# D's load, GpSimd's start and the last softmax tile reordered at the attention-to-recurrence border

**Trace summary.** How to read it: one execution, slowest core, us unless ns; L and a number is a source line. 1 busy time by engine, 2 the same in 40 slices (tenths; PEclk the granted TensorE clock), 3 DMA queues, 4 the chain that set the end, 5 groups by cost and what they waited for, 6 DMA issues and landing times. The chain is left out here.

```text
span 689.9 us, 12950 instructions
## 1 busy us (share of the span) xinstructions
PE 657.4 (95%) x5696; PEld 343.4 (50%) x5696; DVE 319.2 (46%) x666; ACT 95.1 (14%) x157; POOL 78.5 (11%) x93
## 2 busy tenths in 40 slices
PE   9999999999978999999998998999999999999996
PEld 4488888864535545554555322533432443243342
DVE  2796558634753577556656610111111102010797
ACT  2302012022210000000001120102001201010222
POOL 2020010000003330233123100000000000040222
PEclk9999999999998999999999998999999999999999
DMA  9960000061169231031129999989999998999953
GB/s 335 415 217 2 2 2 1 1 245 64 63 202 427 104 112 41 32 123 62 52 84 396 352 379 359 376 302 388 347 390 342 380 340 324 394 357 380 411 206 129
DMA packets 27416, 157.57 MB, mean 228 GB/s; under 512 B 3584, under 2 KB 4576, under 8 KB 13920
## 3 DMA queue, kind: packets, MB, share of 16 engines
q1 hardware_dynamic: 24192, 147.73, 56.3%
q10 hardware_dynamic: 3168, 9.01, 3.4%
HBM read 144.67 MB, written 12.06 MB: 227 GB/s over the span
## 5 line engine op out<-in xcount | busy, mean ns | idle before, releaser
L1693 PE MATMUL ps<-mem 128*32 128x512 f32 x1024 | 132.2, 598 | 1.7 <-ACT mem L583 1.7
L1579 PE MATMUL ps<-mem 128*128 128x512 f32 x256 | 114.3, 598 | 0.0
L1402 PE MATMUL ps<-mem 128*128 128x256 f32 x448 | 100.2, 382 | 0.0
L583 ACT ACTIVATE mem<-ps 128x512 f32<-128x512 f32 (+1 forms) x83 | 45.6, 560 | 395.0 <-PE ps L1360 255.5
L1402 PEld LDWEIGHTS ps<-mem 128*128 128x128 f32 x448 | 84.2, 190 | 12.3 <-issue 1.0
L1374 PE MATMUL ps<-mem 128*128 128x512 f32 x192 | 86.3, 597 | 0.0
L1240 DVE TENSOR_TENSOR mem<-ps,mem 128x512 f32<-128x512 f32 x16 | 11.1, 691 | 147.1 <-PE ps L1693 147.0
L1579 PEld LDWEIGHTS ps<-mem 128*128 128x128 f32 x256 | 47.6, 192 | 53.0 <-issue 52.6
L1796 PE MATMUL ps<-mem 128*32 128x512 f32 x512 | 65.9, 609 | 5.9 <-DMA mem<-in_L_ffn_d_w_dram 5.8
L1808 PE MATMUL ps<-mem 128*32 128x256 f32 x1024 | 65.8, 381 | 3.9 <-DMA mem<-in_L_ffn_d_w_dram 3.8
L509 POOL TENSOR_TENSOR mem<-mem 128x1 f32<-128x1 f32 (+3 forms) x26 | 18.9, 725 | 418.2 <-DVE mem L1213 199.5
(11 more groups left out here) (163 smaller groups left out, 517.9 us busy)
## 6 DMA issues: line engine op xcount, KB each, us to landing
mem<-in_L_ffn_d_w_dram SPq DMA_DIRECT2D x86, 1024.0 KB, 7.1
mem<-in_x_dram SPq DMA_DIRECT2D x2, 2048.0 KB, 19.2
mem<-in_xT_dram SPq DMA_DIRECT2D x2, 2048.0 KB, 25.3
mem<-in_WqT_dram SPq DMA_DIRECT2D x4, 1024.0 KB, 24.5
mem<-in_WoT_dram SPq DMA_DIRECT2D x1, 4096.0 KB, 12.5
mem<-in_x_dram SPq DMA_DIRECT2D x8, 512.0 KB, 3.5
mem<-in_L_ffn_agg_w_dram SPq DMA_DIRECT2D x4, 1024.0 KB, 8.4
mem<-in_L_ffn_gate_w_dram SPq DMA_DIRECT2D x1, 4096.0 KB, 20.7
```

Source lines behind the costliest of these rows:

```text
L583: return nc.scalar.activation(dst, src, ACT.Copy)
L1402: last = nc.tensor.matmul(to, w[:, k, :], xs[:, k, :], start=k == 0, stop=k == QUAD - 1)
L1579: last = nc.tensor.matmul(bank(2 + n), oT[:, g, k, :], woT[:, k, n * BANK:(n + 1) * BANK], start=(k == 0), stop=(k == KD - 1))
L1693: last = nc.tensor.matmul(bank(4 + n)[r, :], zT[:, k, r], gw[:, k, n * BANK:(n + 1) * BANK], start=(k == 0), stop=(k == KD - 1))
```

**Timings so far.**

- time, median of 3: 686.72 us (685.28 to 691.18)
- the profiled execution: time / span: 691.71 us / 689.9 us
- TensorE busy, of the span: 657.4 us (95%)
- VectorE / ScalarE / GpSimd busy: 319.2 / 95.1 / 78.5 us
- mean granted TensorE clock: 0.989

**Computes.**

```python
x = x + xattn(layernorm(x), ctx_512)      # 16 heads, causal softmax over 32 keys, out @ Wout.T
x = x + attn(layernorm(x))                # the recurrence, with the skip D:
    # Bu = einsum('btd,nd->btn', x, gamma[:, None] * B)   (re and im)
    # h_re, h_im = A_re*h_re - A_im*h_im + bu_re, A_re*h_im + A_im*h_re + bu_im
    # y  = H_re @ C_re.T - H_im @ C_im.T + D * x
x = x + ffn(layernorm(x))                 # 4 steps over the last tokens, gate = sigmoid(x @ gate_w + gate_b)
```

**Patch.** Three moves. (1) The third softmax buffer lies where `state` will be, and no longer on D, so D is loaded behind the output projection's weights and B. `state` is zeroed once the last softmax tile is transposed, with its own semaphore. (2) GpSimd's first `residual` waits for D only behind its power, ahead of the multiplication. (3) VectorE does `weights(7)` and `turned_weights(7)` ahead of `residual(0, 0)`.

```diff
@@ memory
-        soft.append(shaped(take(HEADS * SQ, R_SKIP), h=HEADS, k=SQ))
+        soft.append(shaped(take(HEADS * SQ, R_STATE), h=HEADS, k=SQ))
@@ sync
             sp.dma_start(bT, bT_d).then_inc(b_in, 16)
+            sp.wait_ge(q_read, Q_END)
+            sp.dma_start(dskip, Dskip[None, :].broadcast_to([P, D])).then_inc(dskip_loaded, 16)
             sp.wait_ge(proj_full, PROJ)
             sp.dma_start(cT, cT_d).then_inc(c_in, 16)
...
             next_x(1)
-            sp.wait_ge(pT_ready, G)
-            sp.dma_start(dskip, Dskip[None, :].broadcast_to([P, D])).then_inc(dskip_loaded, 16)
             sp.wait_ge(o_full, 2 * G)
@@ gpsimd
-            for u in state:
-                then(nc.gpsimd.memset(u, 0.0))
...
                 power_of(rstd, veps, power).then_inc(rstd_ready, 1)
                 if xd is not xd_last and g:
                     pool.wait_ge(c_read, 2 * g + 1)
+                if g == 0:
+                    pool.wait_ge(dskip_loaded, 16)
                 pool.wait_ge(x1n_ready, g + 1)
                 nc.gpsimd.tensor_tensor(xd, x1n, dskip, ALU.mult).then_inc(xd_half, 1)
...
-            pool.wait_ge(dskip_loaded, 16)
+            pool.wait_ge(pT_ready, G)
+            for u in state:
+                nc.gpsimd.memset(u, 0.0).then_inc(state_zero, 1)
             for g in range(G - 1):
                 residual(g)
@@ scalar
-            act.wait_ge(const_ready, 2)
+            act.wait_ge(state_zero, 2)
@@ vector
             shifted(7)
-            residual(0, 0)
             weights(7)
             turned_weights(7)
+            residual(0, 0)
             residual(0, 1)
```

**Estimate beforehand.** The prediction took TensorE to bound the kernel (657.4 of 689.9 us busy). Waits of 7.9 us plus 1.5 us of clock made 9.4 us, less 0.9 us for reappearing waits: 678.2 us, range 675.5 to 682.5.

**After the run.** New time over old: 0.983, so faster.

| | before | after |
|---|---|---|
| time, median (range) of 4 runs each, same chip | 688.05 us (685.28 to 691.18) | 676.04 us (674.30 to 676.93) |
| ratio, 95% interval | | 0.983 (0.9801 to 0.9859) |
| profiled execution: time / span | 691.71 / 689.9 us | 676.50 / 674.7 us |
| TensorE busy in it | 657.4 us (95%) | 651.7 us (97%) |
| mean granted clock in it | 0.989 | 0.999 |

The change makes the kernel about 11 us faster: 12.0 us by these medians, and 10.3 to 10.9 us against 30 later runs of the kernel before (medians of 686.98 and 686.35 us, in two later sessions). The profiled execution of before took longer than any of its 34 timed runs, so the two spans, 15.2 us apart, overstate it. A ratio leaves out runs over 1.5% above the fastest of their kernel; in all that follows this is one run, of 693.88 us.

A forecast was written before the change was run, and what follows sets the result against it.

The forecast's parts named there:

- The power follows the variance at once, x1n is in time: At the border, with GpSimd's D wait behind the power: x1n ready about 1.7 us after the variance, TensorE's 6.2 us wait gone.
- The new order takes the 1.7 us wait for the last softmax tile away: On VectorE at the border: moving the residual behind the softmax tile ends TensorE's 1.7 us wait for the last weighted values.
- The clock dip behind the long stop goes, about 1.5 us: TensorE's transposes behind the 6.2 us wait ran slow; without the idle stretch they and following matmuls gain about 1.5 us.
- Sum 9.4 us: Total gain at the border: 7.9 us from both TensorE waits plus 1.5 us from the clock dip.
- Less 0.9 us for waits that reappear, mostly in the weight stream: Taken off the 9.4 us sum for waits coming back, mostly in the weight stream, where DMA is over 90% busy.
- New load of D and the memsets fall where there is room: The new load of D and the two memsets were to fall where DMA and GpSimd have room; no cost given.
- The way to a slower kernel: Weight stream shifted against its loads adds 3 us in each of four steps: 12 us lost, 689.3 us; slower 0.03.

**Why the prediction was right, and where it was 2 us off.**

**The main cause.** TensorE sets the end, and it stood still 6.2 us for x1n (the normalised rows that it has to transpose next) because GpSimd's power, a 0.56 us step, waited for the load of D that only the next step needs. D was loaded last because its place was a softmax buffer's. With D early (and the softmax buffer and the zeroing of `state` moved to make room for it) the kernel took 679.3 us beside 686.4 for before; with the wait moved and D still late 680.8 beside 687.0; with both, and VectorE's order as before, 678.2. These are two cures of one wait, so their gains (7.0 and 6.2 us) don't add up: both together brought 8.7 us.

**"The power follows the variance at once, x1n is in time."** Right. The power moved from 208.75 to 200.22 us and TensorE's stop from 6.21 to 0.27 us.

**"The new order takes the 1.7 us wait for the last softmax tile away."** Right. The wait is gone after the change and back (1.6 us) when the order alone is undone, at 678.2 us against 676.0 (a difference that the intervals don't resolve). The order alone brought 1.9 us: D was still late, and TensorE still stopped 4.7 us.

**"The clock dip behind the long stop goes, about 1.5 us."** Right in kind, 0.2 us small. With seven matmuls filling the stop and nothing else changed, the stretch behind it shrank from 6.01 to 4.31 us. The granted clock of before, from 204 to 218 us (last but two column):

```profile
204.00:211.00 7.00, 0.79 (x4) 0.65 (x4) 1.41 (x2) 0.00 (x0) 1.24 (x2) 0.71 0.92 340
211.00:218.00 7.00, 7.00 (x30) 4.54 (x29) 1.85 (x3) 0.60 (x1) 4.39 (x2) 0.80 1.04 451
```

By slices of 1 us it is 0.98 from 206 to 207 us and 0.50 from 207 us on, so it fell inside the stop (204.17 to 210.38 us). The Trainium skill (TensorE: Matmul & The Clock Gate, What's actually happening) says that "the default state is throttled, and activity releases the throttle"; these rows agree. The same page (HAM oscillation — how this bites in real kernels) puts the loss at half of the throttled time. Where TensorE worked all through it this agrees: with D early alone, a mean clock of 0.76 over 7 us is 3.4 us at 1.2 GHz, and the two groups of matmuls in it took 1.6 us more than at the full clock. At the border of before it does not: the two rows above make 6.9 us at 1.2 GHz, and the loss was 1.7 us, not 3.4, as half of them lay in the stop, where TensorE had nothing to do.

**"Sum 9.4 us."** Measured between the same two points of TensorE's program, the border gave 23.50 - 14.12 = 9.4 us. That it fits so closely is in part luck: the waits gave 7.6 us and not 7.9, as 0.27 us stayed, and the clock 1.7 us and not 1.5. It is also the sum of one execution, in which D took 8.2 us to land. In the three other traces with the late load it took 5.4, 5.4 and 6.8 us, and with VectorE's order changed and 5.4 us of load the stop was 4.7 us. How long it is in most executions of before is not known.

**"Less 0.9 us for waits that reappear, mostly in the weight stream."** This is the step that failed, by sign. Nothing reappeared: TensorE's waits for the third layer's weights were 10.9 us before and 9.4 us after. Instead the gain by medians was 10.3 to 12.0 us, above the sum. In the traced pair 2.8 us of the excess are a second dip of the clock that only the execution of before had, behind a stop of 3.48 us for a weight load where after has one of 3.04 us. The traced executions of the eight kernels, one of each, fall in two groups at this load. The four with the late D all show 1.2 GHz there (stops of 2.2 to 3.5 us), the four with the early D do not (stops of 2.5 to 3.0 us). With one execution of each this is a hint and no proof, and nothing shows how D would do it. Whether the change makes such dips rarer or four runs were lucky stays open: the change with 7.7 us of extra matmuls took 9.1 us more with a clock of 0.996 in place of 0.998, but the ranges of the clock overlap.

**"New load of D and the memsets fall where there is room."** Right. The memsets took 0.77 us, 2.77 us ahead of the power. D was issued at 144.7 us and landed 16.3 us later, 39 us before the power.

**The way to a slower kernel**, more DMA waits and dips in each step of the stream, did not come.

**What to carry to other kernels.**

Look at what a short step on a side engine waits for, not only at how long it takes: a wait written once ahead of a loop holds every step of it, and here it made the last load of a stage into TensorE's longest stop. Price a stop with the slow matmuls behind it, measured against the same instructions at the full clock (6.2 us of stop cost 7.9). Where one wait has two cures, test each alone before adding their gains, and trust the sum of the rows until a row shows where something is lost.

**What the runs showed of the hardware.**

How long TensorE stood still did not decide by itself whether its clock fell. Behind stops of 2.02 us (early D alone), 2.23 and 2.37 us (before with seven matmuls added) and 3.48 us (before) the rows show 1.2 GHz; behind 1.6 us (the order undone) and 3.04 us (after) they don't. Nor did the fall always come inside the stop: it did in the 6.2 us stop of before, and with early D alone it came when TensorE had been at work again for half a microsecond (1.00 to 199 us, 0.76 from 199 to 200 us, 0.50 from 200 us on, the stop having ended at 198.97 us).

The executions of the kernel before differ by 7 us (684.3 to 691.2 us over 34 runs), more than half of this change's gain, so one traced pair is a poor measure of a difference of 2 us.

A load of 512 KB of D, issued among the queued weights at about 200 us, took from 5.4 us (before with only VectorE's order changed, and before with seven matmuls added) to 8.2 us (before) from issue to landing, and 16.3 us behind 5 MB at 145 us, where nothing waited for it. How long a load takes matters less than where it is issued.
